# Top-128 attention block on one core: a unit's verdict summed on TensorE instead of GpSimd, and four engines' orders of work rewritten

## Chip, core and metric

The kernel runs on one core of a Trainium2 chip. The metric is the device time of one execution in microseconds (us); three executions of the kernel before took 5146.7, 5157.06 and 5164.5 us, so their median is 5157.06 us. One execution was taken by the hardware profiler, and every row below comes from that one. Engines are named as in the profile: PE (TensorE, with PEld for its weight loads), DVE (VectorE), ACT (ScalarE), POOL (GpSimd), SP (the engine that issues most DMAs).

## What is computed

The input is a batch of two images of 512 channels on 48 x 48 = 2304 positions. The block computes queries, keys and values by 1x1 convolutions, then attention with 8 heads of depth 64 in which each query keeps only its 128 largest scores, then an output projection with a residual, and a two-layer network with batch normalisation. The part that matters here, cut from the reference:

```python
scores = jnp.einsum('bhnd,bhmd->bhnm', q, k) * DHEAD ** (-0.5)
kth = jax.lax.top_k(scores, TOPK)[0][..., -1:]
masked = jnp.where(scores >= kth, scores, jnp.finfo(scores.dtype).min)
attn = jax.nn.softmax(masked, axis=-1)
o = jnp.einsum('bhnm,bhmd->bhnd', attn, v)
```

So every one of 2 x 8 x 2304 rows of 2304 scores needs the value of its 128th largest score.

## The kernel before

The program is a chain of stages: `project`, `guess`, `attend`, `output_projection`, `widen`, `narrow`. The change touches `attend` alone (lines 460 to 1103).

`attend` works in **units** of 3 tiles of 128 query rows (384 queries); a head has 6 units, and there are 96 in all. Each unit passes through these steps:

- PE `score` makes the scores of half a tile (6 matmuls of 384 columns into the three banks of the single PSUM buffer `ps_s`), six halves to a unit. DVE `keep_half` copies each half to SBUF and takes its maxima. `ps_s` is single: the next half can't be scored before the last one is kept (`kept`), nor kept before it is scored (`scored`).
- ACT `count_tile` counts by a Sign activation how many scores of each row lie above a threshold. There are three rounds; POOL `start_search` sets the first threshold, and `move_threshold` moves it between the rounds (`placed`, `counted`).
- DVE `lower` and `largest` take the largest scores below the last threshold, tile by tile, then `merge` and `judge` pick the 128th score of each row and write into `verdict` (128 partitions x 4) whether it is certain for the three tiles, and their sum. POOL `place_ranks` supplies the ranks.
- POOL sums `verdict` over the 128 partitions by `partition_all_reduce` into `all_verdict`. DVE `settle` reads the total into a register and branches: if any row is uncertain it runs `repair` (some dozens of instructions, rarely `search_all`).
- DVE `mask` writes masks of the first two tiles, ACT `mask_last` that of the third (`masked`, `settled`, `last_masked`).
- PE `turned_scores` makes the transposed scores with masks and the row maxima subtracted, two chunks of 128 keys at a time (9 pairs to a unit, two PSUM buffers `ps_t`). ACT `exp_pair` exponentiates a pair, PE `weighted` multiplies it with the values into `ps_o`. ACT `move_out` empties `ps_o`, SP stores it. PE `turn_maxima` transposes the row maxima into columns 384 to 511 of `ps_s`, and ACT `make_shift` copies them out.

All this is a software pipeline written out by hand: each engine has a `window(k)` that lists, in a fixed order, what it does for units k+2 to k-3, and `windows` runs it for all k, 12 windows to a turn of a hardware loop. Each engine takes its instructions strictly in this order, and waits on counting semaphores. DVE's and PE's windows are in the listing below; the verdict's path is `judge` (end of DVE's window k-1) to POOL's first step of window k, to DVE's `settle` after its second `keep_half` in window k, to the masks, to PE's first step of window k:

```python
# POOL, window(k)
pool.wait_ge(judged.sem, upto(judged, k - 2, 1, 0, turn))
nc.gpsimd.partition_all_reduce(all_verdict[:], verdict[:], P, ...).then_inc(agreed.sem, 1)
# DVE, settle(u)
dve.wait_ge(agreed.sem, upto(agreed, u, 1, 0, turn))
rows_found = dve.value_load(all_verdict[0:1, UNIT:UNIT + 1], min_val=0, max_val=P * UNIT)
with dve.If(rows_found < P * UNIT):
    repair(u)
```

Of the kernel before, what the change touches and what calls it, by code (L numbers as in the profile page):

```python
# [8 lines left out]
I32 = mybir.dt.int32  # L9
# [4 lines left out]
P = 128  # L14
# [8 lines left out]
UNIT = 3  # L23
UQ = UNIT * P
# [24 lines left out]
def wait_apart(eng):  # L49

    eng.nop(nofuse=True)
# [405 lines left out]
CHUNK_PAIRS = TILES // 2  # L457


def attend(nc, t, first_t, span):  # L460
# [12 lines left out]
    with ctx:  # L473
# [41 lines left out]
        quadrants, repaired = sb("quadrants", [1, 4]), sb("repaired", [1, 1], I32)  # L515
        verdict = sb("verdict", [P, UNIT + 1])
        found, good = verdict[:, 0:UNIT], verdict[:, UNIT:UNIT + 1]
        all_verdict = sb("all_verdict", [P, UNIT + 1], I32)
        above_now = sb("above_now", [P, UNIT])
        ps_s = ctx.enter_context(nc.psum_tensor("ps_s", [P, 3, 512], F32))  # L520
        ps_t = [ctx.enter_context(nc.psum_tensor(f"ps_t{i}", [P, 2, 512], F32)) for i in range(2)]
# [14 lines left out]
        counted = [stream(f"counted{r}") for r in range(ROUNDS)]  # L536
        ranked = stream("ranked")
        judged = stream("judged")
        agreed = stream("agreed")
        masked = stream("masked", RING * NEAR_TILES)  # L540
        settled = stream("settled")
# [22 lines left out]
        def there(u, turn):  # L564
            return turn is not None or 0 <= u < UNITS

        def upto(st, u, per_unit, n, turn):

            return st.upto(int(u * per_unit + n), turn, int(CYCLE * per_unit))
# [83 lines left out]
        def _(pool):  # L653
# [40 lines left out]
                nc.gpsimd.tensor_tensor(off[:, u % 2], off[:, u % 2], off[:, u % 2], ALU.mult).then_inc(ranked.sem, 1)  # L694

            def window(k, turn):
                if there(k - 2, turn):
                    pool.wait_ge(judged.sem, upto(judged, k - 2, 1, 0, turn))
                    wait_apart(pool)
                    nc.gpsimd.partition_all_reduce(all_verdict[:], verdict[:], P, bass.bass_isa.ReduceOp.add).then_inc(agreed.sem, 1)  # L700
                if there(k + 1, turn):
                    start_search(k + 1, turn)
                if there(k, turn):
                    move_threshold(k, 1, turn)
                if there(k - 1, turn):
                    place_ranks(k - 1, turn)
                if there(k + 1, turn):
                    move_threshold(k + 1, 0, turn)

            windows(pool, window)  # L710

        @block.tensor
        def _(pe):
            for st in (scored, turned, summed):
                pe.sem_inc(st.sem, st.open)
            pe.wait_ge(pool_set, 3)
            pe.wait_ge(constants, 6)

            def score(u, half, turn):

# [44 lines left out]
            def turn_maxima(u, turn):  # L765
                if there(u, turn):
# [3 lines left out]
                        last = nc.tensor.matmul(ps_s[0:2, j, UQ:512], neg_max[:, u % RING, j].bitcast(F32), unit[:], start=True, stop=True)  # L770
                    last.then_inc(neg_turned.sem, 1)

            def window(k, turn):
                def both(p):
                    if there(k - 2, turn):
                        weighted(k - 2, p, turn)
                        if p + 2 < CHUNK_PAIRS:
                            turned_scores(k - 2, p + 2, turn)

                def score_if(u, half):  # L780
                    if there(u, turn):
                        score(u, half, turn)

                if there(k - 2, turn):
                    turned_scores(k - 2, 0, turn)
                    turned_scores(k - 2, 1, turn)
                score_if(k + 1, 3)
                both(0)
                both(1)
                score_if(k + 1, 4)  # L790
                both(2)
                score_if(k + 1, 5)
                both(3)
                both(4)
                turn_maxima(k - 1, turn)
                both(5)
                score_if(k + 2, 0)
                both(6)
                score_if(k + 2, 1)
                both(7)  # L800
                both(8)
                score_if(k + 2, 2)

            windows(pe, window)

# [1 line left out]
        def _(act):  # L807
# [35 lines left out]
                nc.scalar.activation(out_rows[:], ps_o[0:D + 1, 0:UQ], ACT.Copy).then_inc(out_moved.sem, 1)  # L843

            def window(k, turn):
                tiles = [(k - 1, 2, 1), (k, 1, 0), (k, 1, 1), (k, 1, 2), (k - 1, 2, 2), (k + 1, 0, 0), (k + 1, 0, 1), (k, 2, 0), (k + 1, 0, 2)]
                for i, (u, r, j) in enumerate(tiles):
                    if there(u, turn):
                        count_tile(u, r, j, turn)
                    if i < UNIT and there(k - 3, turn):  # L850
                        exp_pair(k - 3, CHUNK_PAIRS - UNIT + i, turn)
                        if i == UNIT - 1:
                            move_out(k - 3, turn)
                    if i == UNIT - 1 and there(k - 2, turn):
                        mask_last(k - 2, turn)
                    if i >= UNIT and there(k - 2, turn):
                        exp_pair(k - 2, i - UNIT, turn)
                if there(k - 1, turn):
                    make_shift(k - 1, turn)

            windows(act, window)

# [1 line left out]
        def _(dve):  # L864
# [2 lines left out]
                dve.sem_inc(st.sem, st.open)  # L867
            nc.vector.memset(vals[:, :, :, D:D + 1], 1.0).then_inc(constants, 1)
            nc.vector.memset(low[:], 1.0).then_inc(constants, 1)
            dve.wait_ge(constants, 2)  # L870
            for slot in range(2):
                nc.vector.tensor_copy(keys_one[D:D + 2, slot], low[D:D + 2]).then_inc(constants, 1)
            dve.wait_ge(pool_set, 3)
# [162 lines left out]
            def search_all(u):  # L1036

                for j in range(UNIT):
# [9 lines left out]
                    nc.vector.tensor_copy(kth[:, u % 2, j:j + 1], best_again[:, 7:8])  # L1048
                    dve.drain()

            def settle(u, turn):
                dve.wait_ge(agreed.sem, upto(agreed, u, 1, 0, turn))
                wait_apart(dve)
# [3 lines that stand above are left out]
                    tile_rows_found = dve.value_load(repaired[0:1, 0:1], min_val=0, max_val=UNIT)  # L1057
                    with dve.If(tile_rows_found < UNIT):
                        search_all(u)
                    with dve.Else():  # L1060
                        dve.drain()
                    dve.drain()
# [5 lines left out]
            def window(k, turn):  # L1068
                new, mid, old = there(k + 1, turn), there(k - 1, turn), there(k - 2, turn)
                if mid:  # L1070
                    lower(k - 1, 0, turn)
                if new:
                    keep_half(k + 1, 0, turn)
                if mid:
                    largest(0)
                if new:
                    keep_half(k + 1, 1, turn)
                if old:
                    settle(k - 2, turn)
                    nc.vector.tensor_scalar(steep_kth[:, k % 2:k % 2 + 1], kth[:, k % 2, NEAR_TILES:UNIT], STEEP, None, ALU.mult).then_inc(settled.sem, 1)  # L1080
                    for j in range(NEAR_TILES):
                        mask(k - 2, j, turn)
                if new:
                    keep_half(k + 1, 2, turn)
                if mid:
                    lower(k - 1, 1, turn)
                if new:
                    keep_half(k + 1, 3, turn)
                if mid:
                    largest(1)  # L1090
                if new:
                    keep_half(k + 1, 4, turn)
                if mid:
                    lower(k - 1, 2, turn)
                if new:
                    keep_half(k + 1, 5, turn)
                    negate_maxima(k + 1, turn)
                if mid:
                    largest(2)
                    merge()  # L1100
                    judge(k - 1, turn).then_inc(judged.sem, 1)

# [537 lines left out]
```

## Time and profile before

| What | us |
|---|---|
| median of three executions | 5157.06 |
| the profiled execution, its own time | 5148.38 |
| its span, first to last instruction | 5146.7 |
| first to last verdict of `attend` (95 steps from unit to unit) | 3529.49 |
| PE busy, of the span | 4455.8 (87%) |
| DVE busy | 3659.0 (71%) |
| ACT busy | 3219.7 (63%) |
| POOL busy | 963.0 (19%) |

A line of the timeline reads: start in us from the span's start, duration in us, engine, source line, operation, output <- inputs with their sizes, number of instructions merged, and in brackets the time that the engine stood idle before it and who ended the wait ("issue": nothing that the profile shows). A line of the waits reads: who waited <- for whom: us in total, times, longest. Matmuls are pipelined and their ends are modelled, so a step of PE is best read from the start of one group to the start of the next. PEclk is the granted TensorE clock as a share of 2.4 GHz; 0.5 of it is 1.2 GHz.

### The profile page before, as it was taken

The numbers are of one execution on the slowest core, as the hardware profiler recorded it, in microseconds if no ns is written. First come the engines' busy times: TensorE is split into PE (matmuls) and PEld (weight loads), VectorE is DVE, ScalarE is ACT, GpSimd is POOL, SyncE is SP. The second block draws the span as 40 slices with busy tenths as digits, with TensorE's granted clock in tenths as the row PEclk, the third lists the DMA queues.
The fourth block names the chain that finished last, engine by engine and source line by source line (L and its number), as shares of the span: only waits on it lengthen the run. The fifth ranks groups of instructions, "written<-read, shape, count | busy, mean of one in ns | idle before, by whom it ended". The sixth has DMA issues, their size and how long they took to land. (4 is left out here: it accounts for less than half of the span.)

```text
span 5146.7 us, 80283 instructions
## 1 busy us (share of the span) xinstructions
PE 4455.8 (87%) x23508; PEld 3271.9 (64%) x23508; DVE 3659.0 (71%) x7135; ACT 3219.7 (63%) x3430; POOL 963.0 (19%) x3066
## 2 busy tenths in 40 slices
PE   8996888989979989998779789897899778998997
PEld 7883555555545555555445455554555378998997
DVE  5555888888878887888888788788888453334445
ACT  2223788888868888888668688786888424442002
POOL 0001222222222222222122122222222130000000
PEclk9996899999989999999889899898999889999998
DMA  5441110101101010110101010110100173224334
GB/s 179 155 137 33 43 39 26 41 23 43 42 17 43 24 42 21 43 41 23 38 19 41 18 43 23 42 41 20 41 23 20 41 224 112 105 102 172 95 94 167
DMA packets 253460, 321.52 MB, mean 62 GB/s; under 512 B 105936, under 2 KB 237360, under 8 KB 247792
## 3 DMA queue, kind: packets, MB, share of 16 engines
q1 hardware_dynamic: 241168, 286.83, 19.8%
q0 software_dynamic: 4832, 19.40, 1.1%
q10 hardware_dynamic: 6912, 9.44, 0.5%
q8 instruction: 166, 2.72, 0.2%
q14 instruction: 382, 3.13, 0.2%
HBM read 202.04 MB, written 113.54 MB: 61 GB/s over the span
## 5 line engine op out<-in xcount | busy, mean ns | idle before, releaser
L819 ACT ACTIVATE marks<-scores,now 128x2304 fp8e5<-128x2304 f32 x864 | 1908.7, 2209 | 217.3 <-DVE scores L885 193.6
L761 PE MATMUL ps_o<-probs,vals 128*65 128x384 f32 x3456 | 1277.2, 494 | 18.3 <-ACT probs L826 18.2
L745 PE MATMUL ps_t<-q_cols,keys 128*128 128x384 f32 x1728 | 838.3, 485 | 388.7 <-DVE marks L1065 366.4
L885 DVE TENSOR_SCALAR_CACHE_REDUCE scores<-ps_s 128x1152 f32<-128x1152 f32 x576 | 778.5, 1352 | 421.6 <-PE ps_s L730 408.9
L730 PE MATMUL ps_s<-keys,q_rows 128*128 128x384 f32 x3456 | 798.2, 371 | 113.6 <-DVE scores L885 91.7
L730 PEld LDWEIGHTS ps_s<-keys,q_rows 128*128 128x128 f32 x3456 | 676.9, 210 | 197.0 <-DVE scores L885 170.8
L751 PE MATMUL ps_t<-q_cols,keys_one 66*128 66x384 f32 x1728 | 793.0, 459 | 0.0
L913 DVE MAX8 segment_top<-low 128x8 f32<-128x576 f32 x1152 | 788.2, 746 | 0.8
L826 ACT ACTIVATE probs<-ps_t 128x768 f32<-128x768 f32 x864 | 690.0, 799 | 121.3 <-PE ps_t L751 113.4
L761 PEld LDWEIGHTS ps_o<-probs,vals 128*65 128x65 f32 x3456 | 462.8, 139 | 469.5 <-issue 353.0
L906 DVE SCALAR_TENSOR_TENSOR low<-marks,scores 128x2304 f32<-128x2304 fp8e5 x288 | 735.9, 2555 | 29.3 <-issue 18.5
L745 PEld LDWEIGHTS ps_t<-q_cols,keys 128*128 128x128 f32 x1728 | 360.9, 209 | 544.7 <-DVE marks L1065 308.1
L747 PE MATMUL ps_t<-unit,marks 128*128 128x128 fp8e5 x3456 | 531.2, 239 | 0.0
L747 PEld LDWEIGHTS ps_t<-unit,marks 128*128 128x128 fp8e5 x3456 | 212.1, 104 | 403.4 <-issue 398.5
L748 PE MATMUL ps_t<-minus_unit,steep_marks 128*128 128x128 bf16 x1728 | 403.2, 233 | 0.0
L751 PEld LDWEIGHTS ps_t<-q_cols,keys_one 66*128 66x128 f32 x1728 | 366.9, 212 | 0.0
L590 POOL TENSOR_SCALAR now<-count 128x3 f32<-128x3 f32 x192 | 135.3, 705 | 1222.2 <-ACT marks L819 1218.6
L832 ACT ACTIVATE steep_marks<-scores,steep_kth 128x2304 bf16<-128x2304 f32 x96 | 212.2, 2211 | 205.1 <-DVE steep_kth L1080 205.1
L1392 DVE BATCH_NORM_STATS2 stats<-h 128x6 f32<-128x384 f32 x192 | 102.9, 559 | 253.7 <-ACT h L1367 253.7
L1523 PE MATMUL ebank<-h_hi,w_hi 128*128 128x384 f32 x768 | 258.3, 336 | 22.2 <-DVE h_lo L1561 22.2
L1535 ACT ACTIVATE y<-ebank,bias 128x384 f32 x48 | 23.9, 583 | 396.2 <-PE ebank L1523 396.2
L1353 PE MATMUL dbank<-mid_hi,w_hi 128*128 128x384 f32 x768 | 257.8, 336 | 11.2 <-DVE w_lo L1385 11.2
(237 smaller groups left out, 6547.7 us busy)
## 6 DMA issues: line engine op xcount, KB each, us to landing
scratch_h<-h SPq DMA_DIRECT2D x16, 2304.0 KB, 7.6
h_raw<-scratch_h SPq DMA_DIRECT2D x192, 192.0 KB, 2.4
q_rows<-scratch_q_hi SPq DMA_DIRECT2D x192, 96.0 KB, 2.4
q_rows<-scratch_q_lo SPq DMA_DIRECT2D x192, 96.0 KB, 2.4
q_cols<-scratch_q_hi SPq DMA_DIRECT2D x192, 96.0 KB, 2.4
x_raw<-in_x POOLq DMA_DIRECT2D x12, 768.0 KB, 5.5
scratch_q_hi<-part_hi SPq DMA_DIRECT2D x48, 192.0 KB, 1.9
scratch_q_lo<-part_lo SPq DMA_DIRECT2D x48, 192.0 KB, 1.9
```

The costliest lines, as they stand in the source:

```text
L730: last = nc.tensor.matmul(ps_s[:, c, 0:UQ], q_rows[:, u % 2, part, j * P:(j + 1) * P], keys[:, u // UNITS_PER_HEAD % 2, (h * 3 + c) * UQ:( ...
L745: nc.tensor.matmul(out[:, 0:UQ], keys[:, head, chunk], q_cols[:, u % 2, 0], start=True, stop=False)
L747: nc.tensor.matmul(out[:, j * P:(j + 1) * P], marks[:, u % RING * UNIT + j, chunk], unit8[:], start=False, stop=False)
L748: nc.tensor.matmul(out[:, NEAR_TILES * P:UQ], steep_marks[:, u % 2, chunk], minus_unit[:], start=False, stop=False)
L751: last = nc.tensor.matmul(out[:, 0:UQ], keys_one[:, head, chunk], q_cols[0:D + 2, u % 2, 1], start=False, stop=True)
L761: last = nc.tensor.matmul(ps_o[0:D + 1, 0:UQ], vals[:, head, 2 * p + c], probs[:, (u * CHUNK_PAIRS + p) % 2, c], start=p == 0 and c == 0, ...
L819: nc.scalar.activation(marks[:, u % RING * UNIT + j], kept_scores(u, j), ACT.Sign, bias=now[:, u % RING, j, 0:1], scale=-1.0, accum_out=co ...
L826: nc.scalar.activation(probs[:, n], ps_t[n][:, :, 0:UQ], ACT.Exp, scale=1.0 / RANGE).then_inc(exped.sem, 1)
L885: nc.vector.tensor_scalar(kept_scores(u, j)[:, h * (N // 2):(h + 1) * (N // 2)].rearrange("p (c x) -> p c x", c=3), ps_s[:, :, 0:UQ], 1.0, ...
L906: nc.vector.scalar_tensor_tensor(low[:], marks[:, u % RING * UNIT + j], 0.0, kept_scores(u, j), ALU.min, ALU.add).then_inc(own.sem, own.one())
L913: last = nc.vector.max(segment_top[:, j, s], low[:, s * SEGMENT:(s + 1) * SEGMENT])
L1523: last = nc.tensor.matmul(bank, w[:, k, out], a[:, k % 4], start=k == 0 and q == 0, stop=k == K2 - 1 and q == 2)
```

## The change

The sum over partitions becomes one matmul of PE, `tally`: a column of ones as weights, `verdict` as the moving operand, the four sums into columns 384 to 387 of partition 0 of `ps_s`'s first bank. DVE's `take_verdict` copies them to `all_verdict`, which is now 1 x 4. POOL's all-reduce goes. The orders of PE, ACT, POOL and DVE inside a window are rewritten: ACT does all three tiles of a third round in one window and makes the shift before its last tile, POOL places the ranks a window earlier, PE scores the third half after the first pair of `turned_scores` and no longer at the end of the window before, and DVE settles and masks before its second `keep_half`, with the later halves each moved one place back.

```diff
-        all_verdict = sb("all_verdict", [P, UNIT + 1], I32)
+        all_verdict = sb("all_verdict", [1, UNIT + 1], I32)
+        one_each = sb("one_each", [P, 1])
@@ POOL
             def window(k, turn):
-                if there(k - 2, turn):
-                    pool.wait_ge(judged.sem, upto(judged, k - 2, 1, 0, turn))
-                    wait_apart(pool)
-                    nc.gpsimd.partition_all_reduce(all_verdict[:], verdict[:], P, bass.bass_isa.ReduceOp.add).then_inc(agreed.sem, 1)
                 if there(k + 1, turn):
                     start_search(k + 1, turn)
                 if there(k, turn):
                     move_threshold(k, 1, turn)
-                if there(k - 1, turn):
-                    place_ranks(k - 1, turn)
                 if there(k + 1, turn):
                     move_threshold(k + 1, 0, turn)
+                if there(k, turn):
+                    place_ranks(k, turn)
@@ PE
-            pe.wait_ge(constants, 6)
+            pe.wait_ge(constants, 7)
...
+            def tally(u, turn):
+                pe.wait_ge(judged.sem, upto(judged, u, 1, 0, turn))
+                pe.wait_ge(shift_made.sem, upto(shift_made, u, 1, 0, turn))
+                nc.tensor.matmul(ps_s[0:1, 0, UQ:UQ + UNIT + 1], one_each[:], verdict[:], start=True, stop=True).then_inc(tallied.sem, 1)
...
                 if there(k - 2, turn):
                     turned_scores(k - 2, 0, turn)
+                score_if(k + 1, 2)
+                if there(k - 2, turn):
                     turned_scores(k - 2, 1, turn)
+                both(0)
                 score_if(k + 1, 3)
-                both(0)
                 both(1)
...
                 both(5)
                 score_if(k + 2, 0)
+                if there(k - 1, turn):
+                    tally(k - 1, turn)
                 both(6)
+                both(7)
                 score_if(k + 2, 1)
-                both(7)
                 both(8)
-                score_if(k + 2, 2)
@@ ACT
-                tiles = [(k - 1, 2, 1), (k, 1, 0), (k, 1, 1), (k, 1, 2), (k - 1, 2, 2), (k + 1, 0, 0), (k + 1, 0, 1), (k, 2, 0), (k + 1, 0, 2)]
+                tiles = [(k, 1, 0), (k, 1, 1), (k, 1, 2), (k + 1, 0, 0), (k + 1, 0, 1), (k, 2, 0), (k, 2, 1), (k + 1, 0, 2), (k, 2, 2)]
                 for i, (u, r, j) in enumerate(tiles):
                     if there(u, turn):
                         count_tile(u, r, j, turn)
-                    if i < UNIT and there(k - 3, turn):
-                        exp_pair(k - 3, CHUNK_PAIRS - UNIT + i, turn)
-                        if i == UNIT - 1:
+                    if i == 0:
+                        if there(k - 3, turn):
+                            exp_pair(k - 3, CHUNK_PAIRS - 1, turn)
+                        if there(k - 2, turn):
+                            mask_last(k - 2, turn)
+                        if there(k - 3, turn):
                             move_out(k - 3, turn)
-                    if i == UNIT - 1 and there(k - 2, turn):
-                        mask_last(k - 2, turn)
-                    if i >= UNIT and there(k - 2, turn):
-                        exp_pair(k - 2, i - UNIT, turn)
-                if there(k - 1, turn):
-                    make_shift(k - 1, turn)
+                    if i == 7 and there(k - 1, turn):
+                        make_shift(k - 1, turn)
+                    if i and there(k - 2, turn):
+                        exp_pair(k - 2, i - 1, turn)
@@ DVE
+            nc.vector.memset(one_each[:], 1.0).then_inc(constants, 1)
+            def take_verdict(u, turn):
+                dve.wait_ge(tallied.sem, upto(tallied, u, 1, 0, turn))
+                nc.vector.tensor_copy(all_verdict[:], ps_s[0:1, 0, UQ:UQ + UNIT + 1]).then_inc(agreed.sem, 1)
...
                 if mid:
                     lower(k - 1, 0, turn)
+                if old:
+                    take_verdict(k - 2, turn)
                 if new:
                     keep_half(k + 1, 0, turn)
                 if mid:
                     largest(0)
-                if new:
-                    keep_half(k + 1, 1, turn)
                 if old:
                     settle(k - 2, turn)
...
                 if new:
-                    keep_half(k + 1, 2, turn)
+                    keep_half(k + 1, 1, turn)
                 if mid:
                     lower(k - 1, 1, turn)
                 if new:
-                    keep_half(k + 1, 3, turn)
+                    keep_half(k + 1, 2, turn)
                 if mid:
                     largest(1)
                 if new:
+                    keep_half(k + 1, 3, turn)
+                if mid:
+                    lower(k - 1, 2, turn)
+                if new:
                     keep_half(k + 1, 4, turn)
                 if mid:
-                    lower(k - 1, 2, turn)
+                    largest(2)
                 if new:
                     keep_half(k + 1, 5, turn)
                     negate_maxima(k + 1, turn)
                 if mid:
-                    largest(2)
                     merge()
                     judge(k - 1, turn).then_inc(judged.sem, 1)
```

## Rows read from the trace of the kernel before

**Rows 1.** Busy time by stretches: the stage, then three units. Columns: us, engines, clock, DMA.

```profile
524.93:4054.42 3529.49, 3060.20 (x15819) 1964.36 (x15820) 2895.62 (x5611) 2789.31 (x2823) 868.04 (x2902) 0.92 0.13 32
...
2136.15:2174.04 37.89, 33.83 (x172) 22.01 (x171) 29.76 (x57) 30.13 (x31) 9.40 (x31) 0.91 0.08 22
2174.04:2206.40 32.36, 30.02 (x168) 18.96 (x167) 29.61 (x58) 28.98 (x31) 8.43 (x31) 1.00 0.10 26
...
2242.31:2276.70 34.39, 32.22 (x172) 20.93 (x170) 29.76 (x57) 29.73 (x31) 8.75 (x31) 0.95 0.09 25
```

**Rows 2.** The last instruction of `judge` (line 960): how many, first and last start.

```profile
L960 DVE TENSOR_REDUCE verdict<-verdict x96: 155/156/159, 524.8 to 4054.3; 128x1 f32<-128x3 f32 x96
```

**Rows 3.** Busy time by stretches: the five units with a repair, summed.

```profile
sum 307.54, PE 170.02 PEld 108.96 DVE 239.14 ACT 152.80 POOL 46.95; mean PE 34.00 PEld 21.79 DVE 47.83 ACT 30.56 POOL 9.39
```

**Rows 4.** Waits of DVE and of PE in the stage.

```profile
DVE scores L885 <- PE ps_s L730: 368.3, 171, 4.5
DVE steep_kth L1080 <- issue: 121.5, 59, 5.0
...
DVE low L906 <- issue: 18.5, 7, 3.2
...
PE ps_t L745 <- DVE marks L1065: 366.4, 87, 26.1
```

**Rows 5.** Timeline of a unit in which the branch costs nothing, at a high clock: DVE.

```profile
2174.06 2.56 DVE L906 SCALAR_TENSOR_TENSOR low<-marks,scores 128x2304 f32<-128x2304 fp8e5 x1
2176.54 1.35 DVE L885 TENSOR_SCALAR_CACHE_REDUCE scores<-ps_s 128x1152 f32<-128x1152 f32 x1
...
2177.82 2.74 DVE L913 MAX8 segment_top<-low 128x8 f32<-128x576 f32 x4
...
2181.80 2.74 DVE L1065 TENSOR_SCALAR marks<-scores,kth 128x2304 fp8e5<-128x2304 f32 x2
...
2194.34 1.36 DVE L885 TENSOR_SCALAR_CACHE_REDUCE scores<-ps_s 128x1152 f32<-128x1152 f32 x1 [1.90 <-PE ps_s L730]
...
2206.25 0.16 DVE L960 TENSOR_REDUCE verdict<-verdict 128x1 f32<-128x3 f32 x1
```

**Rows 6.** The same unit: PE.

```profile
2184.66 0.41 PE L745 MATMUL ps_t<-q_cols,keys 128*128 128x384 f32 x1 [1.46 <-DVE marks L1065]
...
2187.09 1.22 PE L730 MATMUL ps_s<-keys,q_rows 128*128 128x384 f32 x6
...
2202.71 0.82 PE L770 MATMUL ps_s<-unit,neg_max 128*2 128x128 f32 x6
...
2205.97 1.22 PE L730 MATMUL ps_s<-keys,q_rows 128*128 128x384 f32 x6
2207.12 1.18 PE L761 MATMUL ps_o<-probs,vals 128*65 128x384 f32 x3
```

**Rows 7.** The same unit: ACT.

```profile
2184.46 2.20 ACT L819 ACTIVATE marks<-scores,now 128x2304 fp8e5<-128x2304 f32 x1
...
2187.35 2.21 ACT L819 ACTIVATE marks<-scores,now 128x2304 fp8e5<-128x2304 f32 x1
...
2201.67 0.19 ACT L819 ACTIVATION_READ_ACCUMULATOR marks<-scores,now 128x1 f32 x1
```

**Rows 8.** The same unit: POOL, the last instruction of `move_threshold`.

```profile
2205.73 0.20 POOL L683 TENSOR_TENSOR now<-ends,part 128x3 f32<-128x3 f32 x1
```

**Rows 9.** A unit in which the branch costs: DVE, its sequencer (durations ns) and POOL.

```profile
2030.93 2.74 DVE L913 MAX8 segment_top<-low 128x8 f32<-128x576 f32 x4
...
2032.51 0.44 POOL L700 PARTITION_ALL_REDUCE all_verdict<-verdict  x1 [5.83 <-issue]
...
L1054 DVEq TENSOR_LOAD <-all_verdict x1: 306/306/306, 2033.0 to 2033.0; - x1
...
L1055 DVEq COMPARE_BRANCH  x1: 72/72/72, 2033.7 to 2033.7; - x1
...
2037.14 0.15 DVE L1080 TENSOR_SCALAR steep_kth<-kth 128x1 f32<-128x1 f32 x1 [2.20 <-issue]
```

More of the change, by code:

```diff
@@ L538, in attend @@
         judged = stream("judged")
+        tallied = stream("tallied")
         agreed = stream("agreed")
@@ L869, in _ @@
             nc.vector.memset(low[:], 1.0).then_inc(constants, 1)
-            dve.wait_ge(constants, 2)
+            nc.vector.memset(one_each[:], 1.0).then_inc(constants, 1)
+            dve.wait_ge(constants, 3)
             for slot in range(2):
```

## The prediction

> **What bounds the kernel now.** I read the stretches first. From the first to the last verdict the attention stage takes 3529.49 us, 68% of the span [rows 1], for 96 verdicts, so 95 steps [rows 2]. That is 37.15 us a unit. Five units run a repair and take 307.54 us together, 61.5 each [rows 3]; the other 90 take (3529.49 - 307.54) / 90 = **35.8 us**. In this stage DVE is busy 30.5 us a unit (2895.62 / 95), PE 32.2 and ACT 29.4 [rows 1], so no engine is full, yet none has more than a fifth to spare. The bound is the handing over between the three.
>
> The single units show how it goes wrong. One takes 32.36 us at a granted clock of 1.00, one 34.39 at 0.95, one 37.89 at 0.91 [rows 1], with the same work. Next the waits. PE waits 366.4 us for DVE's masks at the head of its window, DVE 368.3 us for scores, and 121.5 us in 59 of the 96 verdicts before line 1080, the first instruction behind the branch of `settle` [rows 4]. In the unit of 32.36 us that last wait is missing and PE stands still 1.46 us for the masks [rows 5, 6]. In the unit of rows 9 POOL has its sum by 2032.95, the sequencer reads it at 2033.0 and branches at 2033.7, and line 1080 starts only at 2037.14, 4.14 us after the read; 2.20 us of that DVE is idle. So the wait at the verdict is the branch, and the all-reduce, some 6 us after `judge` and beside DVE's work, is mostly not what ends last.
>
> The page "Runtime: NRT & Kernel Launch" of the Trainium skill, section Instruction fetch mechanics, says that a taken branch whose target lies outside the two blocks of code held must fetch it before execution goes on. The trace agrees in kind: 59 of 96 verdicts wait and the others don't, though the code of all is the same. By that rule the branch can cost at any of the 12 places of a turn again once the code has moved.
>
> **The change, part by part.** I follow the loop that closes through PE and DVE, from the start S of PE's first pair of a unit to that of the next, with durations of the unit at full clock.
>
> PE, S to the end of its first score half for the next unit: 2207.12 - 2184.66 = 22.46 us without a wait [rows 6]. The third half's score moves into this stretch: 2207.12 - 2205.97 = 1.15 us. It waits for `keep_half` 1, which now starts as the masks end and takes about 1.36, against 1.2 for the first pair (half of 2187.09 - 2184.66) [rows 5, 6]: 0.2 us. PE reaches `tally` at S + 23.8.
>
> Tally: not in this trace. Above, all three transposes of the maxima, 0.82 us; below, a tenth of that, as it has 4 columns of one matmul for 384. I take a third, 0.27 us [rows 6], the price of one such matmul. Its second wait, for the shift, is one that the score before it already has (line 727), so nothing. `take_verdict`: below 0.08, half of the smallest DVE instruction shown, above 0.35 with its hops; I take 0.16, that of the reduction of 3 columns [rows 5]. The verdict is in at S + 24.2.
>
> DVE, from there to the masks: a keep 1.28, four MAX8 2.74, then 2.86 from the first mask to PE's start (2184.66 - 2181.80), with 0.07 for line 1080 [rows 5, 6]: 6.95. The loop closes at S + **31.2 us**. DVE alone needs 32.36 - 1.90 + 0.16 = 30.6 [rows 5], so it is just under.
>
> The keeps' waits: the 1.90 us before the fifth half [rows 5] came from two pairs of PE between two halves; now one pair stands between any two, and on the schedule above each later half is scored before DVE asks for it. I cost them at nothing; the cover is DVE's 2.5 to 2.7 us of `lower` or `largest` between keeps, and if PE's clock halves it is gone.
>
> The branch: the sum now lands on DVE's own copy, so the sequencer can read it while the keep and the MAX8 run, 4.02 us of cover [rows 5] for 4.14 us from read to line 1080 [rows 9]. Left: 0.2 us in 59 of 96, 0.1 us a unit.
>
> ACT: it is busy 28.98 us in that unit [rows 1], nine counts with an exponential at 2187.35 - 2184.46 = 2.89 each [rows 7] and 3 us of small work, so 2 us lie free; `mask_last` still starts when line 1080 ends and runs beside DVE's masks. Nothing. POOL: the all-reduce goes. `move_threshold` to round 1 must fit between the count's end and the next window's first count. It took 2205.93 - 2201.86 = 4.07 us [rows 7, 8]; the shift, two exponentials and a count that lie between take about 4.2. A miss of some tenths falls into ACT's 2 us. SP: its loads wait for the same events, and issue a window or half a window ahead, so nothing. The constant of ones is one memset at the start.
>
> The loop's back-edge, 18.5 us before `lower` in 7 windows [rows 4], lies bare now: 0.2 us a unit, where part of it was hidden.
>
> The clock: after the tally PE has 30.0 + 0.3 us of work a unit [rows 1, 6], so it stands still some 0.9 us before the masks, against 1.46 in the unit at 1.00 and more in those at 0.91. The units with a gap like 1.46 run at 1.00 or at 0.95, and 0.95 costs 34.39 - 32.36 = 2.03 us [rows 1]. With the smaller gap I take it in one unit of four: 0.5 us (0 to 2.0).
>
> Sum: 31.2 + 0.1 + 0.2 + 0.5 = **32.0 us** a unit, 3.8 less than 35.8. For 90 units 342 us. A repair runs as before, with PE at a low clock behind it; I take half the gain, 2 us, for each of 5. Together 352 us off the profiled execution's own 5148.4 us gives 4796; the median of the runs is 8.7 us above that execution, so **4805 us**.
>
> **The rivals.**
>
> *Low clock in every unit.* The PE gap is smaller but still there once a unit. If it pulls the clock down each time, 2.03 us instead of 0.5: 33.5 us a unit, 2.3 saved, 207 us and 10 for repairs, about 4940 us. For it: the unit of 34.39 us had no branch wait either. Against: the one of 32.36 us, with two gaps.
>
> *The branch is not covered.* In rows 9 the sequencer read the sum with a running MAX8 and a keep still ahead of it, two or three instructions. The new order needs six there (a keep with its accumulator read, four MAX8). If it can be three ahead only, the read falls 2 us later, and DVE waits 2.1 us in 59 of 96 units; PE's gap becomes 3.0 us, and the clock then costs 2.0 to 3.5 (37.89 - 32.36 - 2.07 for the branch). That makes 35.3 to 36.8 us in three fifths, 31.7 in the rest, some 34 us: 5000 to 5060 us.
>
> The page "Advanced Engine Details and Errata" of the Trainium skill, section Engine Queue Depths, gives VectorE a queue of 8; by it six fit. No row here shows more than three.
>
> *Slower: the tally holds PE.* PE is in order, so behind a tally that waits for `judge` stand three pairs, a score and the next unit's first pair. By the schedule `judge` ends at S + 21.1 (30.6 less the 9.5 from `lower` to the masks' end), 2.7 us before PE gets there. If DVE waits for scores by w us a unit, the step is at least 30.6 + w, and from 2.7 on PE stands still as well. It is slower than now from w = 5.2; with w = 6 it is 36.6 us, 5230 us. For it: the waits for scores are 368.3 / 95 = 3.9 us now [rows 4]. Against: they come from two pairs between halves and from the low clock behind PE's gap at the masks, and both shrink.
>
> *It doesn't do what it says*: were the sum of 384 ones and zeros not exact on PE, every unit would be repaired, 25.7 us more for each of 90, some 7450 us. Small whole numbers speak against it; under 1 in 100.
>
> **How the numbers follow.** Forecast 0.60 at 4805; low clock in every unit 0.17 at 4940; branch not covered 0.16 at 5000 to 5060; tally holding PE 0.04 at 5230; about as before 0.03. The lower end: no clock loss, tally and copy at their lower ends (0.2 less) and a hidden back-edge give 31.1, a little above DVE's floor of 30.6; 0.9 to 1.1 us for 95 units, so 4700. The upper end takes in the low clock in every unit with some tenths, 4970. A measurement here can tell about 0.3%, 15 us, from no change (the runs lie within 18 us). Faster by more than that: 0.60 + 0.17 + 0.16 = 0.93; same 0.03; slower 0.04.
>
> **What would show it.** Right: steps from verdict to verdict of 31 to 32 us in most units, a clock near 1.00 with an occasional 0.95, no wait of DVE for scores over half a us, line 1080 within 0.3 us of the last MAX8, PE's wait for the masks around 1 us, POOL without its 6 us stretch. Wrong: line 1080 with 2 us idle (branch), a clock of 0.95 throughout, DVE idle before line 885, or the copy of the verdict waiting well over half a us for PE, which would say that PE's chain is longer than 23.8 us.

## The result and the profile after

Four executions of the kernel after took 4761.3 to 4767.4 us, median **4762.7 us**, against 5158.0 us for four of the kernel before on the same chip: a ratio of 0.9237 (95% interval 0.9220 to 0.9255), 395 us faster. The profiled execution took 4762.5 us. The forecast was 4805 us, faster, with a range of 4700 to 4970.

The stretches of the profile after, to be read beside [rows 1 to 3], are the stage from first to last verdict, two ordinary units (from the end of one `judge` to that of the next), and the five units with a repair, summed. The verdict's last instruction is now line 968, and runs 96 times from 522.7 to 3673.9 us.

```profile
522.80:3674.10 3151.30, 2870.55 (x16029) 1842.17 (x16030) 2888.01 (x5706) 2765.23 (x2824) 1093.07 (x2817) 0.97 0.15 36
1987.90:2019.30 31.40, 29.92 (x171) 19.30 (x170) 29.60 (x58) 29.09 (x30) 11.58 (x30) 1.00 0.10 26
2019.30:2050.90 31.60, 30.18 (x172) 19.38 (x171) 29.63 (x58) 29.32 (x31) 12.95 (x30) 1.00 0.10 26
...
sum 292.16, PE 162.89 PEld 106.24 DVE 239.07 ACT 148.70 POOL 47.34; mean PE 32.58 PEld 21.25 DVE 47.81 ACT 29.74 POOL 9.47
```

The stage lost 378 us (3529.5 to 3151.2). The repairs now take 58.4 us each, and the other 90 units (3151.2 - 292.2) / 90 = **31.77 us**, where they took 35.8. DVE and ACT do what they did before in the stage (2888 and 2765 us, before 2896 and 2789); the clock column has gone from 0.92 to 0.97. PE's busy time fell from 3060 to 2871 us with the higher clock. So the work of DVE and ACT did not shrink, waiting did. POOL alone got busier, 868 to 1093 us, although its all-reduce is gone. That is the row that my forecast has no word for.

The waits of the same stage, to be read beside [rows 4]:

```profile
ACT marks L825 <- POOL now L685: 212.1, 101, 6.7
...
PE ps_t L743 <- DVE marks L1077: 148.0, 14, 26.7
...
DVE all_verdict L1061 <- PE ps_s L774: 71.1, 87, 5.2
DVE scores L893 <- PE ps_s L728: 56.9, 100, 1.6
PE ps_t L743 <- issue: 45.2, 70, 0.6
...
DVE steep_kth L1092 <- issue: 11.1, 6, 6.1
```

DVE's wait for scores fell from 368 to 57 us, that behind the branch from 121.5 to 11.1, PE's for DVE's masks from 366 to 148 us, mostly at the repairs (14 waits, the longest 26.7 us). In 70 other units PE waits some 0.65 us at the same place with "issue" as the reason; what ends it is seen below. New are DVE's wait for the tally, 0.8 us each, and, in the first line, one that has nothing to do with the verdict: ACT's counts wait 212 us for POOL's last step of `move_threshold` (line 685), where they waited 1.4 us in the whole stage before.

The timeline of one unit shows both. DVE, its sequencer and PE first:

```profile
2019.30 2.56 DVE L914 SCALAR_TENSOR_TENSOR low<-marks,scores 128x2304 f32<-128x2304 fp8e5 x1
2022.72 0.15 DVE L1061 CAST all_verdict<-ps_s 1x4 int32<-1x4 f32 x1 [0.86 <-PE ps_s L774]
2022.93 1.36 DVE L893 TENSOR_SCALAR_CACHE_REDUCE scores<-ps_s 128x1152 f32<-128x1152 f32 x1
...
2024.21 2.73 DVE L921 MAX8 segment_top<-low 128x8 f32<-128x576 f32 x4
2026.86 0.14 DVE L1092 TENSOR_SCALAR steep_kth<-kth 128x1 f32<-128x1 f32 x1
2026.91 2.74 DVE L1077 TENSOR_SCALAR marks<-scores,kth 128x2304 fp8e5<-128x2304 f32 x2
...
L1066 DVEq TENSOR_LOAD <-all_verdict x1: 313/313/313, 2023.3 to 2023.3; - x1
...
1998.97 0.41 PE L743 MATMUL ps_t<-q_cols,keys 128*128 128x384 f32 x1 [0.65 <-issue]
...
2022.49 0.19 PE L774 MATMUL ps_s<-verdict,one_each 128*1 128x4 f32 x2
...
2028.42 1.50 PE L759 MATMUL ps_o<-probs,vals 128*65 128x384 f32 x4 [0.77 <-ACT probs L832]
2030.57 0.41 PE L743 MATMUL ps_t<-q_cols,keys 128*128 128x384 f32 x1 [0.65 <-issue]
```

The sum goes from PE to DVE in 0.23 us, the sequencer reads it at 2023.3, beside the keep, and line 1092 starts as the last MAX8 ends. The masks end at 2029.65, but PE starts only at 2030.57. ACT and POOL show what it waits for:

```profile
2022.36 0.80 ACT L832 ACTIVATE probs<-ps_t 128x768 f32<-128x768 f32 x1
2025.36 2.22 ACT L825 ACTIVATE marks<-scores,now 128x2304 fp8e5<-128x2304 f32 x1 [2.20 <-POOL now L685]
...
2028.27 2.20 ACT L838 ACTIVATE steep_marks<-scores,steep_kth 128x2304 bf16<-128x2304 f32 x1
...
2019.08 0.20 POOL L592 TENSOR_SCALAR now<-count 128x3 f32<-128x3 f32 x1 [8.35 <-ACT marks L825]
2019.43 2.50 POOL L594 TENSOR_TENSOR to_point<-now,ends 128x12 f32<-128x12 f32 x1
2021.90 0.24 POOL L595 TENSOR_SCALAR side<-now 128x3 f32<-128x3 f32 x1
...
2025.07 0.20 POOL L685 TENSOR_TENSOR now<-ends,part 128x3 f32<-128x3 f32 x1
...
2027.00 1.37 POOL L675 COPY now<-first_t 128x3 f32 x1
```

`move_threshold` takes 2019.08 to 2025.27, 6.2 us and not the 4.07 of [rows 7, 8], because its second instruction, one of 12 elements a partition that otherwise takes 0.21 us, lasts 2.50 us: from 2019.43 to 2021.93, until DVE's `lower` is over (2019.30 to 2021.86). ACT's count starts 2.20 us late for it, so the exponential behind it and `mask_last` are late too, the latter until 2030.47, 0.8 us after DVE's masks. PE's `turned_scores` needs both, and starts 0.1 us after `mask_last` ends, here as in 75 of 95 units.

### The profile page after: what moved, and what is told of

Read it like the earlier page. It is cut to its first block and busy times, and to the rows that moved or that the text cites. A ratio compares the mean times of both kernels' runs of the same rounds, so it can differ in the third digit from the quotient of the medians.

```text
span 4760.9 us, 80184 instructions
## 1 busy us (share of the span) xinstructions
PE 4264.0 (90%) x23700; PEld 3149.1 (66%) x23700; DVE 3652.1 (77%) x7232; ACT 3194.8 (67%) x3430; POOL 1189.0 (25%) x2970
## 5 line engine op out<-in xcount | busy, mean ns | idle before, releaser
L743 PE MATMUL ps_t<-q_cols,keys 128*128 128x384 f32 x1728 | 795.3, 460 | 201.7 <-DVE marks L1077 148.0
L728 PE MATMUL ps_s<-keys,q_rows 128*128 128x384 f32 x3456 | 758.1, 356 | 49.6 <-DVE scores L893 28.3
L749 PE MATMUL ps_t<-q_cols,keys_one 66*128 66x384 f32 x1728 | 731.9, 424 | 0.0
L728 PEld LDWEIGHTS ps_s<-keys,q_rows 128*128 128x128 f32 x3456 | 639.4, 196 | 89.9 <-issue 42.0
L743 PEld LDWEIGHTS ps_t<-q_cols,keys 128*128 128x128 f32 x1728 | 333.0, 193 | 387.5 <-issue 215.1
L592 POOL TENSOR_SCALAR now<-count 128x3 f32<-128x3 f32 x192 | 52.7, 275 | 1847.0 <-ACT marks L825 1847.0
L745 PE MATMUL ps_t<-unit,marks 128*128 128x128 fp8e5 x3456 | 496.2, 225 | 0.0
L745 PEld LDWEIGHTS ps_t<-unit,marks 128*128 128x128 fp8e5 x3456 | 198.7, 98 | 374.1 <-issue 365.8
L746 PE MATMUL ps_t<-minus_unit,steep_marks 128*128 128x128 bf16 x1728 | 380.6, 220 | 0.0
L749 PEld LDWEIGHTS ps_t<-q_cols,keys_one 66*128 66x128 f32 x1728 | 331.7, 192 | 0.0
```

What stands on the lines that cost most here:

```text
L728: last = nc.tensor.matmul(ps_s[:, c, 0:UQ], q_rows[:, u % 2, part, j * P:(j + 1) * P], keys[:, u // UNITS_PER_HEAD % 2, (h * 3 + c) * UQ:( ...
L743: nc.tensor.matmul(out[:, 0:UQ], keys[:, head, chunk], q_cols[:, u % 2, 0], start=True, stop=False)
L745: nc.tensor.matmul(out[:, j * P:(j + 1) * P], marks[:, u % RING * UNIT + j, chunk], unit8[:], start=False, stop=False)
L746: nc.tensor.matmul(out[:, NEAR_TILES * P:UQ], steep_marks[:, u % 2, chunk], minus_unit[:], start=False, stop=False)
L749: last = nc.tensor.matmul(out[:, 0:UQ], keys_one[:, head, chunk], q_cols[0:D + 2, u % 2, 1], start=False, stop=True)
```

## The experiments

"A step" below is the mean over 85 units: those without a repair, less the first three and the last two steps. By this count it is 35.9 us in the kernel before and 31.8 in the kernel after; of the latter ACT is busy 29.4 and waits 2.2 for POOL.

**1. The new orders, with the old all-reduce.** POOL's sum at the head of its window again, no `tally`, no copy.

```diff
...
+                if there(k - 2, turn):
...
+                    nc.gpsimd.partition_all_reduce(all_verdict[:], verdict[:], P, ...).then_inc(agreed.sem, 1)
...
-                    tally(k - 1, turn)
...
-                    take_verdict(k - 2, turn)
```

> The new orders of all four engines, but the verdict is summed by POOL's all-reduce at the head of POOL's window, as before; no tally, no copy. Theory A (the orders live on the early, cheap verdict): POOL now reaches the all-reduce only after it has moved the thresholds and placed the ranks, some 5 to 6 us behind judge, and needs 5.8 us for it, and 7 us pass on POOL behind it; the branch then lies bare. Line 1080's place comes 5 to 9 us later than with the tally: 36 to 41 us a unit, 5200 to 5600 us in all, slower than the kernel before. Rival B (the orders alone bring the gain, the sum's engine is a side matter): 31.6 to 32.5 us a unit, 4760 to 4850 us.

Measured: 5782.3 us, ratio 1.1233 (1.1209 to 1.1257), a step of 42.9 us. The waits from 1000 to 3200 us (50 units), then one unit:

```profile
PE ps_t L747 <- DVE marks L1079: 556.7, 50, 34.0
...
DVE steep_kth L1092 <- issue: 467.1, 50, 15.5
...
2000.91 0.16 DVE L970 TENSOR_REDUCE verdict<-verdict 128x1 f32<-128x3 f32 x1
...
2014.08 0.44 POOL L702 PARTITION_ALL_REDUCE all_verdict<-verdict  x1 [6.10 <-issue]
...
2018.47 0.15 DVE L1092 TENSOR_SCALAR steep_kth<-kth 128x1 f32<-128x1 f32 x1 [10.09 <-issue]
```

Theory A holds, and the cost is higher than it said. In this unit the verdict was done at 2001.1, the all-reduce's record ended at 2014.5 and line 1092 started at 2018.5: the sum comes 13.4 us after the verdict, and DVE is idle for 10.1 us before line 1092. Of the 13.4 us POOL needs 6.9 for steps that stand ahead of the all-reduce. The orders are worth nothing without the tally; they put the read where only a quick sum is ready.

**2. The tally alone.** The old orders of all engines, with `tally` behind the first score of the next unit, the copy behind the first `lower`, and no all-reduce.

```diff
...
-                    nc.gpsimd.partition_all_reduce(all_verdict[:], verdict[:], P, ...).then_inc(agreed.sem, 1)
...
+                    tally(k - 1, turn)
...
+                    take_verdict(k - 2, turn)
```

> The kernel before with tally and copy in place of the all-reduce, all orders as before. Theory A: the branch is covered in all units (1.3 us a unit of 35.8), and the gap of PE before the masks falls to some 1.5 us in all of them, so the clock's loss falls from about 2 us to about 1 us; the wait of 1.9 us for the fifth half stays: 33.0 to 33.8 us a unit, 4880 to 4960 us. Rival B (the verdict's path brings nothing, only the orders do): 35 to 36 us, 5100 to 5170 us. Rival C (it brings all): 31.6 us, 4760 us.

Measured: 5063.8 us, ratio 0.9831 (0.9808 to 0.9853), a step of 35.0 us. The time lies between the ranges of A and B, nearer to B's. Timeline of one unit, DVE, its sequencer and PE:

```profile
2019.45 0.14 DVE L1059 CAST all_verdict<-ps_s 1x4 int32<-1x4 f32 x1
...
2023.45 1.33 DVE L891 TENSOR_SCALAR_CACHE_REDUCE scores<-ps_s 128x1152 f32<-128x1152 f32 x1
...
2025.73 0.15 DVE L1092 TENSOR_SCALAR steep_kth<-kth 128x1 f32<-128x1 f32 x1 [0.95 <-issue]
...
L1064 DVEq TENSOR_LOAD <-all_verdict x1: 317/317/317, 2022.4 to 2022.4; - x1
...
2020.92 1.32 PE L728 MATMUL ps_s<-keys,q_rows 128*128 128x384 f32 x6 [0.45 <-DVE scores L891]
```

The copy is done at 2019.6, yet the sequencer reads it only at 2022.4. Ahead of the read stands the second keep, and PE ends its score at 2022.2: the read is in order behind the wait of that keep. In 93 of the 96 verdicts it comes 0.11 us after a score of PE ends. So most of the quick sum's lead is wasted, and 0.95 us of the branch still lie bare. Moving `settle` ahead of that keep is what makes the tally pay; experiment 5 takes that back.

**3. The first `lower` taken away from POOL's steps.** The kernel after, with `lower(k, 0)` at the end of DVE's window before, ahead of `merge` and `judge`.

```diff
...
-                if mid:
-                    lower(k - 1, 0, turn)
...
                     negate_maxima(k + 1, turn)
+                if there(k, turn):
+                    lower(k, 0, turn)
                 if mid:
                     merge()
                     judge(k - 1, turn).then_inc(judged.sem, 1)
...
```

> The changed kernel with one thing moved: DVE's lower of the next unit's first tile runs before merge and judge instead of behind them. Theory T1 (the step of 31.6 us is ACT's 29.4 us and its 2.2 us wait for POOL, whose move_threshold stands still while DVE runs lower): the long POOL instruction in the first move_threshold is gone, ACT's wait for POOL falls below 0.4 us, mask_last starts with line 1080's end, PE's first pair comes 0.8 us earlier: 30.7 to 31.0 us a unit, 4690 to 4710 us. Theory T2 (PE's chain to the tally and back through DVE sets the step, as predicted): nothing to gain, 31.4 to 31.8 us a unit, or a little more as judge is 2.5 us later and PE may wait at the tally: 4750 to 4790 us.

Measured: **4693.1 us**, ratio 0.9108 (0.9089 to 0.9126); by the ratios that is 0.0129 x 5158 = 67 us less than the kernel after. The step is 31.1 us. DVE and POOL in one unit:

```profile
2017.29 2.56 DVE L914 SCALAR_TENSOR_TENSOR low<-marks,scores 128x2304 f32<-128x2304 fp8e5 x1
...
2020.18 0.20 POOL L592 TENSOR_SCALAR now<-count 128x3 f32<-128x3 f32 x1 [8.72 <-ACT marks L825]
2020.53 0.21 POOL L594 TENSOR_TENSOR to_point<-now,ends 128x12 f32<-128x12 f32 x1
...
2023.92 0.19 POOL L685 TENSOR_TENSOR now<-ends,part 128x3 f32<-128x3 f32 x1
```

T1 holds, though the step is a tenth above its range: with `lower` over before POOL starts, the same steps take 2020.18 to 2024.11, 3.9 us, and ACT's wait for POOL is gone from the list of waits. What is left are 1.0 us a unit in which ACT's `mask_last` waits for the first instruction behind the branch, and 0.9 us in which PE waits for the masks. The step is near the 30.6 us that the prediction took for DVE alone.

**4. The clock by itself.** The kernel before, with ten matmuls of 384 columns at the head of PE's window, into a PSUM buffer that is written anew right after; nothing reads them.

```diff
...
+            def fill(u, turn):
...
+                for i in range(FILL):
+                    nc.tensor.matmul(ps_t[u * CHUNK_PAIRS % 2][:, 0, 0:UQ], keys[...], q_cols[...], start=True, stop=True)
...
                 if there(k - 2, turn):
+                    fill(k - 2, turn)
                     turned_scores(k - 2, 0, turn)
```

> The kernel before with ten extra matmuls of 384 columns (results overwritten) at the head of PE's window, where PE stands still for the masks; nothing else. They take 1.7 us at the high clock, more than the gap in units without the branch's wait (1.5 us), half of it in the others (3.5 us). Theory A (the low clock behind PE's gap costs the units of before some 2 us on average): mean granted clock of the stage from 0.92 to 0.95 or more, 34.0 to 35.0 us a unit, 4990 to 5080 us. Rival B (the clock's fall is a companion, and DVE's waits come from the order): clock up, time within 15 us of before, or longer by up to 20 us for the fillers.

Measured: 5035.4 us, ratio 0.9768 (0.9747 to 0.9789). The stage up to 3900 us, of a stage that ends at 3948.6 (the clock column, 0.92 in [rows 1]):

```profile
522.80:3900.00 3377.20, 3077.30 (x16549) 2023.62 (x16547) 2858.48 (x5549) 2750.41 (x2794) 860.01 (x2890) 0.95 0.14 33
```

Theory A holds, inside its range. Added work on PE made the kernel before 113 us faster (5148.2 on this chip), 113 / 95 = 1.2 us a step, now 34.7. The time at the lower level, 1.2 GHz, falls from 4.5 to 1.6 us a unit in the clock records of the two traces. So in the kernel before at least 1.2 us of a step were lost to the clock behind PE's stand at the masks; the change, which leaves 0.2 us a unit at the lower level, gets these back among its 4 us.

**5, 6, 7. One engine's order taken back at a time.** DVE's `settle` and masks behind the second keep again; two pairs of PE between two halves again; ACT's and POOL's old lists (as in the diff of the change, read backwards).

```diff
...
+                if new:
+                    keep_half(k + 1, 1, turn)
                 if old:
                     settle(k - 2, turn)
...
-                if new:
-                    keep_half(k + 1, 1, turn)
...
```

> The changed kernel with settle and the two masks put back behind the second keep_half, as before; all else new. Theory A (the read of the verdict stands in DVE's stream behind the second keep's wait for its score, and that score is made late in PE's window): the verdict is read only when PE has scored the second half, some 5 us behind the tally, the branch lies bare again by 1 us or more, masks come 2.5 to 5 us later: 34 to 36.5 us a unit, 4970 to 5190 us. Rival B (only the keep's own 1.3 us moves ahead of the masks): 32.3 to 33.0 us, 4810 to 4880 us. Rival C (hidden): 4750 to 4775 us.

```diff
...
-                score_if(k + 1, 2)
                 if there(k - 2, turn):
                     turned_scores(k - 2, 1, turn)
+                score_if(k + 1, 2)
                 both(0)
+                both(1)
                 score_if(k + 1, 3)
-                both(1)
+                both(2)
...
```

> The changed kernel with PE's third half scored behind two pairs of turned scores and its fourth behind two more pairs, as the kernel before has between its halves; the work and the tally's place are the same. Theory A (DVE's waits for scores come from two pairs between halves): a wait of 1.5 to 2 us before the fourth half is back, DVE's own 30.6 us and this make 32.3 to 33 us a unit with a lower clock here and there: 4820 to 4900 us. Rival B (PE's chain from pair to tally is the step and is unchanged in length, so the wait is taken out of DVE's wait for the tally): 31.5 to 31.8 us, 4750 to 4780 us.

```diff
...
-                tiles = [(k, 1, 0), (k, 1, 1), (k, 1, 2), (k + 1, 0, 0), (k + 1, 0, 1), (k, 2, 0), (k, 2, 1), (k + 1, 0, 2), (k, 2, 2)]
+                tiles = [(k - 1, 2, 1), (k, 1, 0), (k, 1, 1), (k, 1, 2), (k - 1, 2, 2), (k + 1, 0, 0), (k + 1, 0, 1), (k, 2, 0), (k + 1, 0, 2)]
...
```

> The changed kernel with ACT's and POOL's orders as before (no all-reduce); PE and DVE new, tally kept. Theory A (the new order of ACT is needed: in the old one the last count of a first round waits some 2.5 us for the sixth half, and POOL's threshold another 2.2, so ACT needs 29.0 + 4.7 and mask_last, behind three counts, ends last at PE's first pair): 33.7 to 35.2 us a unit, 4940 to 5080 us. Rival B (ACT has 2 us to spare and its order is a side matter): 31.5 to 32.3 us, 4750 to 4830 us.

| Taken back | us | ratio to before | step, us |
|---|---|---|---|
| DVE's settle (5) | 5177.2 | 1.0052 (1.0035 to 1.0069) | 36.4 |
| one pair between halves (6) | 4994.4 | 0.9696 (0.9679 to 0.9713) | 34.3 |
| ACT's and POOL's lists (7) | 5181.7 | 1.0057 (1.0039 to 1.0074) | 36.5 |

The waits from 1000 to 3200 us, of 5, of 6 and of 7:

```profile
PE ps_t L743 <- DVE marks L1077: 300.7, 58, 27.8
```

```profile
DVE scores L893 <- PE ps_s L728: 236.0, 182, 3.7
...
ACT marks L825 <- DVE scores L893: 154.7, 60, 4.2
ACT marks L825 <- POOL now L685: 126.3, 55, 2.4
```

```profile
DVE scores L892 <- PE ps_s L728: 285.9, 122, 5.6
ACT marks L825 <- DVE scores L892: 150.8, 97, 1.8
```

In each, theory A was right in kind; 6 and 7 cost more than it said. In 5, line 1092 comes late and PE waits for DVE's masks 58 times (3.6 us a unit, repairs left out), where the kernel after has 10 such waits in that stretch; the lower clock is back, 5.6 us a unit, and so are DVE's waits for scores, 3.6 us. In 6, DVE waits 3.8 us a unit for scores, but what makes 34.3 us is that ACT then waits 2.5 us for the late half as well, on top of 2.2 for POOL: 29.4 + 2.5 + 2.2 = 34.1. In 7 the waits run through three engines: ACT's counts wait for halves, 2.6 us a unit, DVE's keeps for scores that PE makes late, 5.2 us, and PE for `mask_last`, 2.8 us in most units, as theory A said: PE's first pair starts 0.1 us after `mask_last` ends. Either of 5 and 7 gives back the whole gain. The parts don't add: the tally alone saves 84 us (5148.2 - 5063.8 on one chip), the orders alone cost 634, together they save 395.

**8. POOL's stand, by its length.** The kernel after with nothing moved: the first `lower` of a unit is issued as four instructions of 576 columns.

```diff
...
-                nc.vector.scalar_tensor_tensor(low[:], marks[:, u % RING * UNIT + j], 0.0, kept_scores(u, j), ALU.min, ALU.add)...
+                parts = 1 if j else 4
+                for s in range(parts):
+                    at = slice(s * (N // parts), (s + 1) * (N // parts))
+                    lowered = nc.vector.scalar_tensor_tensor(low[:, at], marks[:, u % RING * UNIT + j, at], 0.0, kept_scores(u, j)[:, at], ALU.min, ALU.add)
...
```

> The kernel after, with the `lower` of the first tile issued as four instructions of 576 columns and not one of 2304; the other two tiles as they were. DVE pays for three more instructions, some 0.06 us each. Theory A (one POOL instruction stands for as long as the one DVE instruction that it meets, and goes on when that ends): in the stretch of the first tile no POOL instruction lasts over about 0.8 us, where one of 2.5 us stood; POOL gets three more of its instructions (0.2 to 0.25 us each) done in that time, so ACT's wait for POOL falls from 2.2 us a unit to about 1.5 and the step by some 0.5 us: 4700 to 4740 us. The long POOL instructions at the other two tiles stay. Theory B (the two engines share a memory port or its rate, so POOL is slowed by what DVE moves, in whatever pieces): the POOL instructions in the stretch are slower all together by the same 2.3 us, ACT's wait stays at 2.2 us, and the time is 4755 to 4785 us, the fixed cost of the pieces included.

Measured: **4698.0 us**, ratio 0.9113 (0.9093 to 0.9134), by the ratios 64 us less than the kernel after, with DVE doing 0.23 us a unit more (2.79 for 2.56). One unit, then ACT's wait for POOL from 1000 to 3200 us (in the kernel after 145.6 us in 71 waits):

```profile
2020.02 2.79 DVE L917 SCALAR_TENSOR_TENSOR low<-marks,scores 128x576 f32<-128x576 fp8e5 x4
...
2020.23 0.61 POOL L598 TENSOR_TENSOR to_point<-to_point,side 128x12 f32<-128x12 f32 x1
2020.98 0.54 POOL L600 TENSOR_TENSOR ends<-ends,to_point 128x12 f32<-128x12 f32 x1
2021.66 0.54 POOL L602 TENSOR_TENSOR width<-ends 128x6 f32<-128x6 f32 x1
2022.35 1.21 POOL L678 TENSOR_TENSOR width<-width,minus_one 128x3 f32<-128x3 f32 x1
...
2024.49 2.22 ACT L825 ACTIVATE marks<-scores,now 128x2304 fp8e5<-128x2304 f32 x1 [1.22 <-POOL now L685]
...
ACT marks L825 <- POOL now L685: 85.9, 64, 1.7
```

Theory A holds. One POOL instruction is stretched per DVE instruction; the first three end 0.06 us after a quarter does. The fourth, line 678, takes 0.89 us by itself and 1.21 here, which is over the 0.8 us that theory A allowed. ACT's wait is down to 1.35 us a unit, and the time came out 2 us below the range. Theory B needs the wait and the time to stay, and falls. The step is 31.1 us: ACT's 29.4 + 1.35 = 30.8, DVE's 30.6 + 0.2 = 30.8, and some tenths.

## Why the prediction was right, and where it was off

- **PE's chain** held. In the unit shown S is 1998.97, and the tally starts at 2022.49, 23.5 us behind it, where 23.8 were forecast; from tally to keep it took 0.44 us (0.27 + 0.16). DVE waits 0.8 us for it, which I had named as a sign that PE's chain is longer than 23.8 us. It is not longer; DVE, with 30.6 us of its own in a step of 31.6, is there first. The rival in which the tally holds PE did not come: DVE's waits for scores are 0.5 us a unit and not 5.2.
- **The keeps** were put at nothing. DVE still waits 0.5 us a unit for scores (100 waits, the longest 1.6 us), where it waited 3.9 before. The cause named was right: experiment 6 puts two pairs of PE between halves again, and 3.8 us are back.
- **The branch** is covered (the 4.14 us less 4.02 of cover leave 0.1 us and not the 0.2 that I wrote, which changes nothing in the term of 0.1). The read comes at 2023.3, 0.6 us after the copy's start, with a keep just begun, its accumulator read and four MAX8 still ahead, and line 1092 follows 3.6 us later without a gap. In all 96 verdicts the read starts within 1 us of the copy. The rival of three in the queue, at 5000 to 5060 us, falls. The page "Advanced Engine Details and Errata" of the Trainium skill, section Engine Queue Depths, gives VectorE a queue of 8; the trace, with six ahead of the read, agrees. Experiment 2 shows the limit: a keep that waits for a score holds the read up by 2.8 us.
- **The clock** was sized too high. The term was 0.5 us a unit, with 0.95 in one unit of four; the units above have 1.00 and the clock records 0.2 us a unit at the lower level (before 4.5), worth half of that, 0.1 us. That the stage still has 0.97 comes mostly from the repairs, with 24 to 27 us at the lower level in each. The rival of a low clock in every unit falls with it. PE's gaps were indeed small, 0.65 and 0.77 us.
- **The step that failed is "ACT ... Nothing" and "POOL ... a miss of some tenths falls into ACT's 2 us".** The 4.07 us of `move_threshold` came from a stretch in which no `lower` ran. In the new order POOL starts those steps as `judge` ends, and so beside `lower`; they take 6.2 us, ACT loses 2.2 us, its whole slack, and the loop is ACT's: 29.4 + 2.2 = 31.6 us. Experiment 3 removes the stand, experiment 8 shortens it, and both come to 31.1; with the order of the change and either of them the kernel takes 4693 to 4698 us, less than both kernels of this case. The forecast's 32.0 was near because errors of opposite sign met: the loop through PE and DVE takes 30.7 us to the masks' end and not 31.2 (1998.97 to 2029.65), the additions of 0.8 were mostly not there, and ACT's lateness, which I had at nothing, adds 0.9 (2029.65 to 2030.57).
- **Repairs** gained 3.1 us each (61.5 to 58.4), not 2.

The 42 us between forecast and result: 0.23 us in 90 units and 1.1 in 5 repairs are 26; 7.5 us were saved outside the stage (profiled executions 385.8 apart, the stage 378.3); and the median of after lies 0.1 us above its profiled execution, where I carried over 8.7.

What of before showed it? The trace of before has the same stand, where it cost ACT next to nothing (1.4 us of waiting for POOL in the whole stage):

```profile
2041.99 1.99 POOL L590 TENSOR_SCALAR now<-count 128x3 f32<-128x3 f32 x1 [1.14 <-ACT marks L819]
...
2041.38 2.55 DVE L906 SCALAR_TENSOR_TENSOR low<-marks,scores 128x2304 f32<-128x2304 fp8e5 x1
```

An instruction that takes 0.2 us elsewhere lasts 1.99 us, until `lower` is over (the two end at 2043.98 and 2043.93). Of 2449 POOL instructions between 560 and 3500 us, 72 last over 1.2 us, and all 72 lie beside a `lower`. I took one duration, from a unit without that meeting.

## What to carry to other kernels

A quick sum pays only if the reader can get to it: place the read of a register ahead of every wait that stands in the same queue, and have a known amount of work in front of it to hide the branch. When an order is rewritten, check each moved helper not only for "does it fit" but for what runs beside it in its new place; a small engine's time is a time beside certain neighbours. In a pipeline where three engines are each within a tenth of full, changes of order don't add up: undoing a part of DVE's order, or that of ACT and POOL, gave back everything.

## What the hardware did that was not expected

A POOL instruction that begins while `lower` runs (VectorE, two inputs from SBUF) stands until that one ends. In the trace of after, between 560 and 3500 us, 215 POOL instructions lie beside a `lower` (each is counted with the DVE instruction that it overlaps longest); 168 are stretched, by 387 us in all, and every one of them ends 0.05 to 0.11 us after its `lower`. All 164 that began while a `lower` ran are among them; the 47 that are not stretched had begun before it. Beside MAX8 (one input) there are 1362 and beside the keeps (input from PSUM) 654, and none is stretched by over 0.15 us. Beside the masks (one f32 input from SBUF, 2304 columns in 1.37 us) 18 of 33 are, like the COPY of 1.37 us above; four of the 18 are MEMSETs, which read nothing. Cutting `lower` in four let POOL do one instruction per piece.

The page "SBUF — State Buffer" of the Trainium skill, section Who interferes with whom, says that a VectorE instruction with two SBUF inputs contends with GpSimd instructions that read SBUF, and that one in a two-port mode contends with GpSimd too; of the latter it says that whoever issues first gets the ports "for the whole instruction" and the other "**fully blocks** (not throttle)". The trace agrees for `lower`, which has two SBUF inputs and blocks in just this way, for MAX8 and for the keeps. That the masks run in a two-port mode is not shown by a row.
